# A planned instruction order that charges TensorE's changes of array shape, and a rearranged last stage

**Profile.** One profiled execution on the slowest core, in us unless ns is written; L12 is line 12 of the kernel. 1 busy time (PEld: TensorE's weight loads), 2 busy tenths in 40 slices (PEclk: granted clock), 3 DMA queues, 4 the chain that ended last, 5 costly groups with the idle time before them and its releaser, 6 DMA issues.

```text
span 4004.6 us, 59026 instructions
## 1 busy us (share of the span) xinstructions
PE 3550.0 (89%) x23055; PEld 1606.8 (40%) x23055; DVE 2497.9 (62%) x4786; ACT 2259.3 (56%) x3258; POOL 1421.1 (35%) x1419
## 2 busy tenths in 40 slices
PE   6778999999789999999987888999999989988987
PEld 5567333433733344334652232333333333333334
DVE  6743544544354346534659878777787778777755
ACT  4524554554245455545313767777777677677773
POOL 5543434334244303430013243443433433433322
PEclk7989999999899999999997999999999999999999
DMA  3021100000210010001111011110110110110100
GB/s 123 11 72 52 50 12 22 12 12 22 79 46 17 23 39 11 17 22 58 35 36 44 25 36 38 44 49 26 45 48 25 52 42 25 52 41 25 43 12 17
DMA packets 139224, 146.21 MB, mean 37 GB/s; under 512 B 37241, under 2 KB 120649, under 8 KB 137238
## 3 DMA queue, kind: packets, MB, share of 16 engines
q1 hardware_dynamic: 135876, 136.16, 11.6%
q0 software_dynamic: 3072, 6.30, 0.5%
HBM read 69.20 MB, written 12.59 MB: 20 GB/s over the span
## 4 chain that ended last, share of the span: by engine, by line
PE 57%; DVE 24%; ACT 9%; POOL 5%; issue 4%; DMA 1%; SPq 0%; POOLq 0%; DVEq 0%; ACTq 0%
PE ps L1998 6%; PE ps L1982 6%; PE ps L2193 5%; DVE c1sm L2970 4%; DVE c0sm L2970 4%; PE ps L2110 3%; PE ps L2179 3%; ACT wA L2442 2%; PE ps L2030 2%; PE ps L1923 2%; PE ps L2137 2%; PE ps L2237 2%; PE ps L2229 2%; PE ps L1866 2%; PE ps L1856 2%
## 5 line engine op out<-in xcount | busy, mean ns | idle before, releaser
L2442 ACT ACTIVATE wA<-ps 128x1024 f32<-128x1024 f32 (+1 forms) x576 | 580.8, 1023 | 192.5 <-PE ps L2179 188.0
L2970 DVE TENSOR_REDUCE c1sm<-ps 128x2 f32<-128x1024 f32 x384 | 454.8, 1220 | 103.7 <-PE ps L2137 102.1
L2970 DVE TENSOR_REDUCE c0sm<-ps 128x2 f32<-128x1024 f32 x384 | 453.4, 1220 | 95.1 <-PE ps L2137 93.8
L2745 DVE TENSOR_REDUCE c1sm<-ps 128x2 f32<-128x1024 f32 x128 | 154.4, 1222 | 186.8 <-PE ps L1947 184.8
L2745 DVE TENSOR_REDUCE c0sm<-ps 128x2 f32<-128x1024 f32 x128 | 154.7, 1222 | 164.7 <-PE ps L1947 157.2
L2442 ACT ACTIVATE c0m<-ps 128x1024 f32<-128x1024 f32 (+1 forms) x195 | 199.6, 1024 | 66.0 <-PE ps L2179 64.7
L2442 ACT ACTIVATE wB<-ps 128x1024 f32<-128x1024 f32 (+1 forms) x189 | 193.4, 1023 | 56.6 <-PE ps L2179 55.1
L3104 POOL TENSOR_SCALAR c1sm<-c1sm 128x4 f32<-128x4 f32 x40 | 7.8, 196 | 536.8 <-DVE c1sm L2514 536.7
L2179 PE MATMUL ps<-c0ar 64*128 64x512 bf16 (+1 forms) x864 | 166.5, 388 | 28.8 <-DVE c1sm L2970 12.0
L3104 POOL TENSOR_SCALAR c0sm<-c0sm 128x4 f32<-128x4 f32 x40 | 7.9, 196 | 512.0 <-DVE c0sm L2514 426.6
L1982 PE MATMUL ps<-c0ar 64*128 64x512 f32 (+1 forms) x640 | 177.7, 633 | 10.1 <-DVE c1sm L2745 4.0
(11 more groups left out here) (981 smaller groups left out, 8409.9 us busy)
## 6 DMA issues: line engine op xcount, KB each, us to landing
c0ar<-c0m SPq DMA_DIRECT2D x216, 128.0 KB, 2.4
c1ar<-c0m SPq DMA_DIRECT2D x216, 128.0 KB, 2.4
c0m<-rscr SPq DMA_DIRECT2D x96, 128.0 KB, 3.0
c1m<-rscr SPq DMA_DIRECT2D x96, 128.0 KB, 2.9
wA<-in_x SPq DMA_DIRECT2D x1, 4112.0 KB, 21.9
wA<-in_x SPq DMA_DIRECT2D x1, 4096.0 KB, 12.7
wA<-in_lay SPq DMA_DIRECT2D x3, 1346.0 KB, 5.8
wB<-in_lay SPq DMA_DIRECT2D x3, 1346.0 KB, 5.6
```

What stands on the lines that cost most here:

```text
L2442: e.activation(P.ap[0:n, :, :], u.ap[0:n, :].rearrange("p (a q) -> p a q", a=2), ACT.Exp, scale=S8).then_inc(*A(("P8", n0, s, k), free=[u]))
L2745: e.tensor_reduce(c.sm[:, 2 * (g % 2), 2 * j:2 * j + 2], u.ap.rearrange("p (h k) -> p h k", h=2)[:, :, 0:n], AX, ALU.max, negate=True).the ...
L2970: e.tensor_reduce(c.mneg[:, j, :, s // 4, s % 4], u.ap.rearrange("p (a k) -> p a k", a=2), AX, ALU.max, negate=True).then_inc(*V(free=[u]))
```

**Starting point.**

| what | value |
|---|---|
| median of 3 runs | 3996.13 us (3988.41 to 3999.48) |
| the profiled execution's own time, and its span | 4006.4 us, 4004.6 us |
| TensorE busy | 3550.0 us, 89%, 23055 matmuls |
| VectorE busy | 2497.9 us, 62% |
| ScalarE busy | 2259.3 us, 56% |
| GpSimd busy | 1421.1 us, 35% |
| chain that ended last | PE 57%, DVE 24%, ACT 9%, POOL 5%, issue 4% |
| score matmuls, line 1982 | 640 with mean 633 ns and 640 with mean 624 ns |

**Task.**

```python
def _L3_ffn_ref(hidden_states, w_router, W1, b1, W2, b2):
    B, S, D = hidden_states.shape
    k = int(S * CAPACITY_FACTOR)                    # 256 of 512
    scores = jnp.einsum('bsd,d->bs', hidden_states, w_router)
    top_scores, top_idx = jax.lax.top_k(scores, k)
    weights = jax.nn.sigmoid(top_scores)
    selected = jnp.take_along_axis(hidden_states, top_idx[:, :, None], axis=1)
    h = jax.nn.gelu(jnp.einsum('bkd,df->bkf', selected, W1) + b1)
    processed = jnp.einsum('bkf,fd->bkd', h, W2) + b2
    update = weights[:, :, None] * processed
    ...
    return output                                   # hidden_states + update at top_idx
```

**Modification.** The planner remembers the array shape of the last TensorE step and adds a price from `TURN` when a step has another shape, and a stage's `keep` to the step's key. This holds in the stages whose `ORDER` has `keep`: "0" to "5", not "6". The TensorE costs of the steps are stated anew without the price, and the parameters of all seven stages are new (below, two of them). In stage 7 the sigmoid's exponential is issued ahead of the comparisons, the comparisons and the expert become two streams, the comparisons of equal scores cover only the diagonal block, and the bias b2 comes into the accumulator by a product with the identity.

```diff
+TURN = {"f": 0.19, "r": 0.1, "d": 0.14, "c": 0.1}
...
-    "2": dict(lag=0.1343, weight=0.0781, even=0.0213, held=0.0244, table=1.5468, apart=51.5142, spread=0, seed=6569, bias=dict(S=-0.101, TAV=-0.222, TVV=-0.473), turns=()),
+    "2": dict(lag=0.1051, weight=0.0869, even=0.0112, held=0.018, table=2.0776, apart=79.7054, spread=0, seed=6569, bias=dict(S=0.338, TAV=-0.222, TVV=-0.473, TAb=0.317, TVA=-0.135, VTV=0.073, TVAV=0.226, T=0.087, TA=0.013), turns=(), keep=0.1882),
...
-    "6": dict(lag=0.0744, weight=0.0116, even=0.002, held=0.2624, table=1.1712, apart=55.6204, spread=0, seed=7961, stagger=13.3148, bias=dict(T=0.244, S=0.373, VTA=-0.191, TVb=-0.054, A=-0.534, VG=-0.949, G=-0.49, TA=-0.046, TAb=-0.043, TAV=0.203), turns=((13, 247, 0.3), (53, 150, 0.0), (379, 276, 0.3), (419, 456, 0.0), (3849, 853, 0), (3874, 138, 0.15), (3874, 642, 1.0), (4746, 100, 0), )),
+    "6": dict(lag=0.0744, weight=0.0116, even=0.0008, held=0.2624, table=1.1605, apart=55.0617, spread=0.0027, seed=2100, stagger=13.3148, bias=dict(T=0.244, S=0.373, VTA=-0.191, TVb=-0.054, A=-0.534, VG=-0.949, G=-0.49, TA=-0.046, TAb=-0.043, TAV=0.203, TVAV=0.587, TVV=0.107, V=0.182), turns=((13, 247, 0.3), (53, 150, 0.0), (379, 276, 0.3), (419, 456, 0.0), (3849, 853, 0), (3874, 642, 1.0), (4746, 100, 0), )),
...
         for eng, cost, *kind in w.chain:
-            cost *= SLOW.get(eng, 1.0)
-            if kind and kind[0] != table:
+            cost *= SLOW[eng] if eng in SLOW and (eng != "T" or self.keep is None) else 1.0
+            if eng == "T" and self.keep is not None:
+                shape = kind[0] if kind else "f"
+                if shape != tile:
+                    tile, cost, turned = shape, cost + TURN[shape], turned + self.keep
+            elif eng == "A" and kind and kind[0] != table:
                 table, cost = kind[0], cost + self.cost
...
-        return (t if begin is None else begin) + self.held * held, r
+        return (t if begin is None else begin) + self.held * held + turned, r
...
-                    (u, P), t = yield Want([("T", 1.27), ("A", 1.03, "exp")], [two, c.P2], st["ready"][g])
+                    (u, P), t = yield Want([("T", 1.085, "r"), ("A", 1.03, "exp")], [two, c.P2], st["ready"][g])
                     emit("sc", c, n0, g, i, chunks[i], u, P, i == nc_ - 1)
...
-                        (acc,), t = yield Want([("T", 1.01)], [banks], tp)
+                        (acc,), t = yield Want([("T", .87, "d")], [banks], tp)
...
# stage7, as planned
+            yield from do("s7a", c, b, chain=[("V", .7)], after=t)
...
-            for j in range(4):
-                t = yield from do("s7c", c, j, chain=[("V", 2.2)], after=t)
-            t = yield from do("s7w", c, b, n, chain=[("V", .5), ("A", .25, "exp"), ("V", .5)], after=t)
-            c.t = yield from experts(c, b, zt, ("zT", n), tz, 1, W7["W1"], W7["W2"], ACT.Gelu_apprx_tanh, W7["b1"], "s7")
+            chosen = []
+
+            def choose(t):
+                te = yield from do("s7e", c, n, chain=[("A", .25, "exp")], after=t)
+                for j in range(4):
+                    t = yield from do("s7c", c, j, chain=[("V", 1.2)], after=t)
+                chosen.append((yield from do("s7w", c, n, chain=[("V", .7)], after=max(t, te))))
+
+            plan.spawn(choose(t))
+            c.t = yield from experts(c, b, zt, ("zT", n), tz, 1, W7["W1"], W7["W2"], ACT.Gelu_apprx_tanh, W7["b1"], "s7", chosen)
...
# TensorE, ex2
+                    e.matmul(acc.ap, IDN, bc4(W7["b2"]), start=True, stop=False, skip_group_check=True)
...
# VectorE: the sum with the bias goes, the comparisons change
-                    e.tensor_tensor(B2, v4(acc.ap), bc4(W7["b2"]), ALU.add).then_inc(*V(free=[acc]))
...
+                if j:
+                    e.tensor_scalar(J1[:, 0:o], SR[:, 0:o], scol[:, j:j + 1], None, ALU.is_ge, ALU.add, accum_out=ge[:, j:j + 1]).then_inc(*V())
+                e.tensor_scalar(J1[:, o:512], SR[:, o:512], scol[:, j:j + 1], None, ALU.is_gt, ALU.add, accum_out=gt[:, j:j + 1]).then_inc(*V())
+                e.scalar_tensor_tensor(out=EQ[:, o:o + 128], in0=SR[:, o:o + 128], scalar=scol[:, j:j + 1], in1=W7["low"],
+                                       op0=ALU.is_equal, op1=ALU.mult, accum_out=eq[:, j:j + 1]).then_inc(*V())
```

More of the change, by code:

```diff
@@ L31 @@
-    "5": dict(lag=0.0949, weight=0.0263, even=0.0061, held=0.012, table=3.6948, apart=0, spread=0.0, seed=2311, bias=dict(G=0.872, TVA=-0.769, TAV=0.748, S=0.899, VG=-1.033, TVb=-0.255, TV=0.185, T=1.359, V=-1.043, TA=0.476, TVAV=0.305, VTA=0.117), turns=((21, 98, 0.6), ), shift=-22.53),
-    "6": dict(lag=0.0744, weight=0.0116, even=0.002, held=0.2624, table=1.1712, apart=55.6204, spread=0, seed=7961, stagger=13.3148, bias=dict(T=0.244, S=0.373, VTA=-0.191, TVb=-0.054, A=-0.534, VG=-0.949, G=-0.49, TA=-0.046, TAb=-0.043, TAV=0.203), turns=((13, 247, 0.3), (53, 150, 0.0), (379, 276, 0.3), (419, 456, 0.0), (3849, 853, 0), (3874, 138, 0.15), (3874, 642, 1.0), (4746, 100, 0), )),
+    "0": dict(lag=0.2288, weight=0.0041, even=0.0207, held=0.1904, table=2.6335, apart=0.0, spread=0.8676, seed=5033, stagger=0, bias=dict(A=-0.569, TVAV=0.375, TV=1.519, TVV=-0.294, VG=-0.166, V=-0.115, G=-0.941, TA=0.509, TAV=0.712), turns=((246, 655, 0.6), (509, 229, 1.0), ), turn=0.1788, keep=0.0),
@@ new lines @@
+    "1": dict(lag=0.1278, weight=0.0086, even=0.0505, held=0.0378, table=0.4459, apart=60, spread=0.0436, seed=3198, bias=dict(A=-0.416, TVA=1.007, VG=-0.088, TV=0.343, T=0.017, S=-0.55, TAV=0.599, TA=0.245, VTA=-0.617), turns=(), keep=0.0963),
+    "2": dict(lag=0.1051, weight=0.0869, even=0.0112, held=0.018, table=2.0776, apart=79.7054, spread=0, seed=6569, bias=dict(S=0.338, TAV=-0.222, TVV=-0.473, TAb=0.317, TVA=-0.135, VTV=0.073, TVAV=0.226, T=0.087, TA=0.013), turns=(), keep=0.1882),
+    "3": dict(lag=0.0519, weight=0.2689, even=0.0003, held=0, table=1.5015, apart=9.6377, spread=0.0, seed=6502, bias=dict(TA=0.2, T=-0.615, S=0.96, VG=-1.263, TVb=-0.441, TAV=0.396, V=0.115, A=0.443, G=-0.007, TVG=0.863, TVV=-0.148, TVA=-0.394), turns=((139, 784, 0.3), (155, 662, 1.0), (397, 673, 0), ), turn=0.0489, keep=0.2653),
@@ new lines @@
+    "4": dict(lag=0.0827, weight=0.0782, even=0.0072, held=0.0117, table=1.5571, apart=19.5039, spread=0, seed=4421, bias=dict(T=-0.006, VG=-0.176, A=0.076, VGVTV=0.259, TVA=0.218, TAV=0.235, G=-0.112), turns=((167, 626, 0.0), (336, 803, 0), (2446, 354, 1.0), ), keep=0.1759),
+    "5": dict(lag=0.0459, weight=0.0146, even=0.0061, held=0.012, table=3.6948, apart=0, spread=0.3107, seed=2311, bias=dict(G=0.872, TVA=-0.769, TAV=0.748, S=0.899, VG=-1.033, TV=0.596, T=1.359, V=-1.043, TA=0.476, TVAV=0.305, VTA=0.117), turns=(), shift=-24.819, keep=0.0),
@@ L215, in __init__ @@
     def __init__(self):
-        self.order, self.live, self.table = [], [], None
+        self.order, self.live, self.table, self.tile = [], [], None, None
         self.clock = {"T": 0.0, "A": 0.0, "V": 0.0, "G": 0.0, "S": 0.0}
@@ L223, in stage @@
         self.spread, self.rng = o["spread"], np.random.RandomState(o["seed"])
-        self.bias = o["bias"]
+        self.bias, self.keep = o["bias"], o.get("keep")
         self.turns, self.steps = list(o["turns"]), 0
@@ L249, in ends @@
             t = max(t, f)
-        begin, held = None, 0.0
-        table = self.table
+        begin, held, turned = None, 0.0, 0.0
+        table, tile = self.table, self.tile
         for eng, cost, *kind in w.chain:
-            cost *= SLOW.get(eng, 1.0)
-            if kind and kind[0] != table:
+            cost *= SLOW[eng] if eng in SLOW and (eng != "T" or self.keep is None) else 1.0
[4 more added lines that the diff above has]
+            elif eng == "A" and kind and kind[0] != table:
                 table, cost = kind[0], cost + self.cost
@@ L264, in ends @@
             r[-1] += (t,)
-        self.would = table
-        return (t if begin is None else begin) + self.held * held, r
+        self.would = table, tile
+        return (t if begin is None else begin) + self.held * held + turned, r
     def idle(self, w):
@@ L306, in merge @@
             idle = 0
-            _, x, ends, self.table = best
+            _, x, ends, (self.table, self.tile) = best
             self.steps += 1
@@ L633, in ln_T @@
             z, t = yield from ln_z(c, src, t, by, dep, n)
-            (u, zt), t = yield Want([("T", .6), ("A", .68)], [banks, dst], t)
+            (u, zt), t = yield Want([("T", .44), ("A", .68)], [banks, dst], t)
             emit("lnt", n, z.ap, z, u, zt, scale, bias, by)
@@ L728, in stage0 @@
                 c.zT.give(zt, t[0])
-                (u,), t = yield Want([("T", .95), ("V", .69)], [banks], t[1])
+                (u,), t = yield Want([("T", .88), ("V", .69)], [banks], t[1])
                 emit("s0w2", c, k, h, u)
@@ L750, in norms, with experts @@
             first["en"] = t[4]
-        def experts(c, b, zt, key, t, n_e, w1, w2, f, b1, last):
+        def experts(c, b, zt, key, t, n_e, w1, w2, f, b1, last, chosen):
```

(86 more changed lines are left out.)

25 lines of the change are left out of this document (10 added, 15 removed).

**Outcome.** The kernel now needs 0.9% less time.

The changed kernel takes 3956.99 us (median of 4 runs, 3950.24 to 3962.24) against 3993.74 us of the kernel before (4 runs). The ratio is 0.991, with a 95% interval from 0.9896 to 0.9924: 37 us faster. The profiled execution has a span of 3955.8 us.

What follows compares the result with a forecast made beforehand. The prediction took TensorE to bound the kernel through the attention stages. From 3996 us it subtracted 24 for avoided shape changes and 8 for the last stage, giving 3964 us, between 3926 and 3993 us.

Steps and rivals of the forecast that it cites:

- TensorE bounds the attention: Attention stages: TensorE busy 188.19 and 185.13 us of 200, so time saved there shortens the span nearly one for one.
- The price of a change, 0.15 us: Attention: a value block's 1.01 us against 0.86 us for two full-shape matmuls, the 0.15 us taken as one shape change.
- How many changes, and how many avoided: Attention: 320 score and 320 value blocks pay 640 x 0.15 = 96 us; about a quarter avoided, near 24 us.
- The reseeded orders elsewhere move some microseconds either way.: Outside the attention orders: reseeded orders should move some microseconds either way; no term in the sum.
- The last stage, 8 us: Last batch's chain: exponential needs only scores, so the expert starts some 8 us earlier; comparisons about 4 us, bias product 0.86 us.
- The other side: Layer stage: greedy order 1.5% worse (29 us) and attention saving nothing, ending near 4017 us; chance of slower 0.08.

**Why the prediction was right.**

**Main cause.** The new order of the two attention stages, 2 and 4, puts score blocks and value blocks, which use different array shapes, into pairs: TensorE's shape changes 689 times in place of 941. With the planner and stages 0 to 5 alone changed, the kernel took 3966.35 us against 3995.25. When the pairs of the changed kernel were taken apart again on TensorE alone, with 161 more changes and nothing else touched, it took 3983.26 us in place of 3956.99. (By the ratios to the kernel before, 0.9962 and 0.991, that is 21 us.) Two scores and two values took 4.21 us in pairs and 4.57 us one by one at the same place, 0.18 us for each of the two changes more.

**TensorE bounds the attention.** The prediction read this from 185 to 188 us busy of 200 and took it that what TensorE saves shortens the span nearly one for one. It held for the most part: the 161 changes added on that engine alone are 161 x 0.18 = 29 us of its time and cost 21 to 26 us.

**The price of a change, 0.15 us.** Taken from one value block, with a change on either side, that was 0.15 us longer than two full-shape matmuls. Between scores and values it measured 0.18 us, nearly right. A change lengthens the blocks on both of its sides: in the changed kernel's trace a score block takes 1.074 us from start to start with no change beside it, 1.17 to 1.18 with one and 1.275 with two, a value block 0.858, 0.91 to 0.96 and 1.010. The 0.15 us is what a value block takes of its two changes, and a score block takes 0.20 of its two. A change to or from the full shape costs a score block as much.

**How many changes, and how many avoided.** The prediction took 640, one for each of 320 score and 320 value blocks, and a quarter avoided, hence 24 us. There were 941 in the attention, 480 of them between a score-shaped block and a value block, and 252 went, 27%: 252 x 0.18 = 45 us. The orders gave 29 us. So the total came out near by luck, by two misses that cancel: more than half again as many changes went as predicted (160), and about a third of their worth was given back.

**Where it was given back.** Stage 2 kept all: 145 fewer changes, 26 us by the price, 28.3 us measured. Stages 4 and 5 kept little: 107 fewer, 19 us by the price, 5.0 us measured. Summing the time from each block's first matmul to the next block's, there:

| step, stages 4 and 5 | before | after |
|---|---|---|
| values | 192.8 us | 179.7 us |
| scores | 203.1 us | 197.8 us |
| fillers | 64.5 us (312) | 73.2 us (368) |
| stage 5's expert products | 90.2 us | 93.7 us |
| output projections | 62.6 us | 64.8 us |

Values and scores did shrink by 18.4 us, as the price says. Fillers, which stand where the planner foresees an idle TensorE, and other blocks grew by 14.4 us. Part of this is likely the clock: its mean was 0.97 of full speed against 0.98, and the clock records put 51.9 us of the stretch at the lower level of 1.2 GHz, in ten pieces, against 34.1 us before, in six. With the new orders alone it was 55.5 us. Where the kernel of before and the one with its value blocks moved together ran the same instructions, a microsecond at the lower level went with 0.47 us of time; by that estimate these 18 to 21 us cost 8 to 10 of the 14 us that are missing. This is read from the traces, and no run took it apart; why the new order meets the lower level more often stays open.

Stages 0 and 1 may have given back some as well: with the new orders they took 383.0, 384.4 and 385.0 us in three traces, with the old ones 384.0 and 375.2 us. Two traces of the old order are too few to tell.

**"The reseeded orders elsewhere move some microseconds either way."** This was so for the change as a whole: stages 0 and 1 took 383.0 us after 384.0, stage 3 took 3.0 us less, the layers 1.1 us less, all within what two traces of the same instructions differ by. It hides that planner and parameters go together. With the old parameters under the new planner the kernel took 4003.71 us, 26.5 us of it lost in stages 0 and 1, where no shape changes; with the new parameters under a planner that charges the price at every step it took 4107.9 us. Stage 2 alone got 20.9 of its 28.3 us without new parameters.

**The last stage, 8 us.** With the old stage 7 and the old parameters of the layers put back the kernel was 9.4 us slower, 3966.35 us (6 us by the ratios to the kernel before), and in the traces the stretch behind the layers' last product took 33.4 us in place of 21.5. The mechanism held: comparisons and exponential left the chain, the comparisons took 4.6 us (about 4 predicted), and the bias product stood in it at 0.86 us. One step was wrong: the exponential did not come ahead of the expert. It came behind the first GELU, and ScalarE loaded three tables of 1.28 us. It cost a wait of only 0.71 us, of a weight load, and no gap between the products, because TensorE's own products now carry the end.

**The other side.** A layer order that falls out worse was named as the strongest danger, at 29 us. The layers took 1902.1 to 1906.4 us in four traces with the new parameters, and 1897.0, 1897.6 and 1904.7 in three with the old: at most a few microseconds worse, far from that, and the two shortest of the seven ran 14 us fewer at 1.2 GHz than the changed kernel's (84 to 85 us against 98).

**What to carry to other kernels.**

Where TensorE is full and its blocks use different array shapes, count the changes in its order and price one by the distance from start to start, not by the duration of a block: a change lengthens the block on both sides of it. Give the price to whatever plans the order: when the value blocks of the kernel before were moved together after planning, without the plan's view of which bank is free, 194 changes went, worth 35 us at 0.18, and the kernel took 4010.44 us against 3996.35, since the scores then waited for the exponentials. A planner's costs and its tuned parameters are one thing: the new planner with the old parameters of stages 0 to 5 was 47 us slower than the whole change, and the new parameters under a planner with other costs 151 us. And before a difference of a few microseconds between two stretches is put down to an edit, compare how long each ran at the lower clock.

**What was not expected of the hardware.**

A change between the shape of 64 rows and that of 64 columns held TensorE for 0.18 us beyond the blocks themselves, part of it in the block before and part in the block behind. In the Trainium skill, "TensorEngine Tiling (Array Packing)", section "Tiling Modes", the list "Key Properties" says that changing the tiling mode drains the engine; the traces agree that the change costs time and give the size, 0.36 us for two, which the page does not state.

ScalarE's way from GELU to the exponential and back cost a load of 1.28 us each time, and nothing more: the first GELU started at 3944.67 for 0.69 us, the load at 3945.38, the exponential at 3946.67. The Trainium skill, "ScalarE: Activation LUTs", section "What ACT_TABLE_LOAD costs", states about 1283 ns for the load and a drain of about 1380 ns on top for every switch. The load agrees; the drain is not seen here, since 0.02 us after the GELU the load began and at its end the exponential.
